# 32x32 diagonal blocks on GpSimd and two doubling levels in place of 16x16 blocks and three, in a gated delta-rule layer

## The diff under test

The blocks that GpSimd inverts become 32x32. There are 64 of them per item, each spread on two partitions (even and odd rows), so that a partition holds 16 rows of 32. The inversion has 31 steps of two operations in place of 15, with r rows and w columns in step s. The stages La, Lb, Xf, the masked copies blkO and the clearing of U's upper blocks (CL) go. Lc to Lf run twice per item, on 8 units (two chunks) at a time, each into 512 columns of a PSUM bank; Lc and Ld now load 64 columns of weights in place of 128, and Le and Lf keep 64. The copies behind them are made of 512 columns on part of the partitions. U is transposed once per item (Lt, four instructions of 32 partitions) in place of 128x512 twice per chunk. B is written by VectorE (BB0 to BB3, two instructions per chunk, its 32-column blocks permuted by AT) in place of GpSimd (E0 to E3). The identity that the inversion starts from comes by DMA from DRAM, the blocks of B are read with each block on two partitions, and the DMAs of store and placement stand behind those of the row parts and weights.

```diff
+C_EYE = C_END
+C_DRAM = C_EYE + SEQ
+AT = (0, 3, 1, 2)
+STEPS = 31
 
...
-        P0 Ra3 La0 P1 Lb0 Rb3 P2 Lc0 Rc3 Ld0 SK Le0 TV GR Lf0 E0 La1 Rb0 TK Lb1 E1 E2 Rc0 P3 Lc1 GT E3 Rd0
-        Ld1 P4 OT0 Le1 P5 La2 Lf1 Ra1 OT1 Lb2 OUT0 OUT1 Rb1 Lc2 OT2 OT3 Rc1 Ld2 Rd1 OUT2 OUT3 G0 Le2 G1 La3
-        Lf2 Ra2 SQ0 SQ1 Lb3 Rb2 SQ2 SQ3 QR1 Lc3 QK0 QK1 Ld3 QK2 Rc2 QK3 QR2 G2 Le3 QR3 Rd2 G3 Lf3""".split(),
+        P0 Ra3 P1 Rb3 Rc3 P2 SK TV GR E0 TK E1 E2 Lc0 P3 GT Ld0 E3 P4 Le0 OT0 P5 Lf0 OT1 Lc1 OUT0 Rb0 OUT1 Ld1
+        Rc0 OT2 Le1 Rd0 OT3 Ra1 OUT2 Lf1 Rb1 OUT3 Rc1 G0 Rd1 G1
+        Ra2 SQ0 SQ1 Rb2 SQ2 SQ3 QR1 QK0 QK1 QK2 Rc2 QK3 QR2 G2 QR3 Rd2 G3""".split(),
     act="""
-        P0 P1 Rb3 H0 Lc0 H1 SK Rc3 P2 Ro3 Le0 TV Lf0 E0 GS Rb0 TK E1 E2 H2 P3 Lc1 FS0 FS1 E3 P4 Le1 Rc0 H3
-        Ro0 Lf1 FS2 P5 FS3 Rb1 Lc2 H4 H5 Rc1 Le2 Ro1 SQ0 SQ1 G0 G1 Lf2 SQ2 SQ3 Lc3 Rb2 QR1 Rc2 Ro2 QR2 QR3
-        Le3 G2 G3 Lf3""".split(),
+        P0 P1 Rb3 H0 H1 Rc3 SK Ro3 P2 TV E0 GS TK E1 E2 H2 Lc0 P3 FS0 FS1 E3 P4 Le0 H3 FS2 P5 Lf0 FS3 Lc1
+        Rb0 H4 Rc0 Le1 Ro0 H5 Lf1 Rb1 Rc1 Ro1 G0 SQ0 SQ1 G1 SQ2 SQ3 Rb2 QR1 Rc2 Ro2 QR2
+        QR3 G2 G3""".split(),
     dve="""
-        Lt0 Lt1 Ra3 La0 Ca0 Cb0 Cc0 Lb0 Ca1 Cb1 Cc1 H0 H1 Ld0 Lt2 Lt3 SK Ca2 Cb2 Cc2 La1 Rs3 FN Lb1 GT Rd0
-        Ld1 H2 Ca3 Cb3 Cc3 OT0 La2 H3 OT1 Ra1 Rs0 Lb2 OUT0 OUT1 Ca4 OT2 Cb4 Cc4 OT3 Ca5 Cb5 Cc5 Ld2 H4 OUT2
-        Rd1 H5 Rs1 OUT3 La3 G0 Ra2 Lb3 G1 SQ3 CL QK0 QK1 Ld3 QK2 QK3 Rd2 Rs2 G2 G3""".split(),
+        Ra3 Ca0 Cb0 Cc0 Ca1 Cb1 Cc1 H0 H1 SK Ca2 Cb2 Cc2 Rs3 FN Lt H2 GT BB0 BB1 Ld0 BB2 BB3 Ca3 Cb3 Cc3 OT0 H3 OT1
+        OUT0 OUT1 Ld1 Rd0 Ca4 Cb4 Cc4 OT2 OT3 Ra1 Rs0 Ca5 Cb5 Cc5 H4 OUT2 OUT3 Rd1 H5 Rs1 G0 G1
+        Ra2 SQ3 QK0 QK1 QK2 QK3 G2 Rd2 Rs2 G3""".split(),
     pool="""
-        SK Rk0 Rk1 FN E0 E1 E2 E3 Rk2 IV0 IV1 IV2 QR1 QR2 QR3""".split())
-BACK = ("FN", "CL", "FS", "OT", "OUT")
+        SK Rk0 Rk1 FN Rk2 IV0 IV1 IV2 QR1 QR2 QR3""".split())
+BACK = ("FN", "FS", "OT", "OUT")
...
-        Xf, X32, X64 = sb("Xf", [P, SEQ]), sb("X32", [P, SEQ]), sb("X64", [P, HG * 64])
+        X32, X64 = sb("X32", [P, SEQ]), sb("X64", [P, SEQ])
         RY = sb("RY", [P, SEQ])
         S, o2 = sb("S", [P, SEQ]), sb("o2", [P, SEQ])
         Kh, OT = two("Kh", SEQ), two("OT", SEQ)
-        blkB, blkU, blkt = sb("blkB", [P, 16, 16]), sb("blkU", [P, 16, 16]), sb("blkt", [P, 64])
-        blkO = sb("blkO", [P, 16, 32])
+        blkB, blkU, blkt = sb("blkB", [P, 32, 32]), sb("blkU", [P, 16, 32]), sb("blkt", [P, 144])
...
-                    n = a.shape[1] // HG
-                    return [a[:, h * n:(h + 1) * n, :] for h in range(HG)]
-
-                def pair(b, h, o):
-                    return b[:, o + 64 * h:o + 64 * h + 64]
-
-                def la(n, p, c):
-                    wait(pe, C["t16"], n, c + 1)
...
+
+                def lc(n, p, c):
+                    wait(pe, C["tt"], n, 2)
                     wait(pe, C["xe64"], n, c)
-                    for h in range(HG):
-                        mm = pe.matmul(pair(bX, h, 0), heads(BP[p], c)[:, h, :], half(T, c, 0, 16)[h], start=True, stop=True)
-                    mm.then_inc(C["x16"].sem, 1)
-
-                def lb_(n, p, c):
-                    wait(pe, C["xm"], n, c + 1)
-                    wait(pe, C["uf"], n, c)
-                    if isinstance(n, int) and n == NI - 1 and c == NC - 1:
...
-
-                def lc(n, p, c):
-                    wait(pe, C["t32"], n, c + 1)
-                    for h in range(HG):
-                        mm = pe.matmul(pair(bX, h, 0), heads(BP[p], c)[:, h, :], half(T, c, 0, 32)[h], start=True, stop=True)
+                    for j in range(8):
+                        mm = pe.matmul(unit(bX, j, 64, 0, 64)[0:64], unit(BP[p], 8 * c + j, P, 64, P), unit(T32, 8 * c + j, 64, 0, 64),
+                                       start=True, stop=True)
                     mm.then_inc(C["x32"].sem, 1)
 
                 def ld(n, p, c):
                     wait(pe, C["xe32"], n, c + 1)
-                    for h in range(HG):
-                        mm = pe.matmul(pair(bZ, h, 0), heads(X32)[:, h, :], half(U[p], c, 1, 32)[h], start=True, stop=True)
+                    wait(pe, C["uf"], n, c)
+                    for j in range(8):
...
-                    for h in range(HG):
-                        mm = pe.matmul(bX[64:128, 64 * h:64 * h + 64], heads(BP[p], c)[:, h, 64:128], heads(T, c)[:, h, 0:64],
+                    wait(pe, C["tt"], n, 4)
+                    for j in range(8):
+                        mm = pe.matmul(unit(bX, j, 64, 0, 64)[64:P], unit(BP[p], 8 * c + j, P, 32, 96), unit(T64, 8 * c + j, 64, 0, 64),
                                        start=True, stop=True)
                     mm.then_inc(C["x64"].sem, 1)
 
                 def lf(n, p, c):
                     wait(pe, C["xe64"], n, c + 1)
-                    for h in range(HG):
-                        mm = pe.matmul(bZ[0:64, 64 * h:64 * h + 64], X64[:, 64 * h:64 * h + 64], heads(U[p], c)[:, h, 64:128],
+                    for j in range(8):
+                        mm = pe.matmul(unit(bZ, j, 64, 0, 64)[0:64], unit(X64, j, 64, 0, 64), unit(U[p], 8 * c + j, P, 64, P),
...
+                    if n == NI - 1 and c == 2:
+                        wait(pe, C["uf"], n, 2)
+                        pe.wait_ge(f_sum, 7)
+                        ones = cs[:, C_ONES:C_ONES + P]
+                        pe.matmul(bZ[:, 0:2], ones, sums[:, 0:2], start=True, stop=True)
+                        for j in range(2, 6):
+                            pe.matmul(bZ[:, 2:3], ones, sums[:, j:j + 1], start=(j == 2), stop=(j == 5))
...
-                    act.mul(halves(X32, 0, 0, 32), bX[:, 0:256].rearrange("p (g u) -> p g u", u=32), -1.0).then_inc(C["xe32"].sem, 1)
+                    x, y = (t.rearrange("p (j m u) -> p j m u", j=8, m=2) for t in (bX[0:64, :], X32[:, :]))
+                    act.mul(y[32:64, :, 0, :], x[32:64, :, 0, :], -1.0)
+                    act.mul(y[96:128, :, 1, :], x[0:32, :, 1, :], -1.0).then_inc(C["xe32"].sem, 1)
 
                 def le(n, p, c):
                     wait(act, C["x64"], n, c + 1)
-                    act.mul(X64[64:128, :], bX[64:128, 0:256], -1.0).then_inc(C["xe64"].sem, 1)
+                    act.mul(X64[64:128, :], bX[64:128, :], -1.0).then_inc(C["xe64"].sem, 1)
 
                 def lf(n, p, c):
                     wait(act, C["z64"], n, c + 1)
-                    act.copy(heads(U[p], c)[0:64, :, 64:128],
-                             bZ[0:64, 0:256].rearrange("p (h u) -> p h u", h=HG)).then_inc(C["uf"].sem, 1)
+                    u = U[p][:, 8 * c * P:8 * (c + 1) * P].rearrange("p (j t) -> p j t", j=8)
+                    act.copy(u[0:64, :, 64:128], bZ[0:64, :].rearrange("p (j u) -> p j u", j=8)).then_inc(C["uf"].sem, 1)
...
-                def la(n, p, c):
-                    wait(dve, C["x16"], n, c + 1)
-                    neg = cs[:, C_NEG:C_NEG + 64].unsqueeze(1).to_broadcast([P, HG, 64])
-                    dve.tensor_tensor(halves(Xf, 0, 0, 16).rearrange("p (h m) u -> p h m u", h=HG),
-                                      bX[:, 0:256].rearrange("p (h m u) -> p h m u", h=HG, m=4),
-                                      neg.rearrange("p h (m u) -> p h m u", m=4), ALU.mult).then_inc(C["xm"].sem, 1)
-
-                def lt(n, p, c):
...
-                    dve.transpose(T[:, c * SEQ:(c + 1) * SEQ], U[p][:, c * SEQ:(c + 1) * SEQ]).then_inc(C["t16"].sem, 1)
-
-                def lb_(n, p, c):
-                    wait(dve, C["z16"], n, c + 1)
-                    if isinstance(n, int) and n == NI - 1 and c == NC - 1:
-
-                        dve.tensor_scalar(thr, bZ[:, 256:259], 0.5 / (F * D), 0.5e-8, ALU.mult, ALU.add).then_inc(f_q, 1)
-                        dve.tensor_scalar(nthr, bZ[:, 256:259], -0.5 / (F * D), -0.5e-8, ALU.mult, ALU.add).then_inc(f_q, 1)
-                    dve.tensor_tensor(halves(U[p], c, 1, 16), bZ[:, 0:256].rearrange("p (g u) -> p g u", u=16),
-                                      halves(U[p], c, 1, 16), ALU.add).then_inc(C["u32"].sem, 1)
...
-                    dve.transpose(T[:, c * SEQ:(c + 1) * SEQ], U[p][:, c * SEQ:(c + 1) * SEQ]).then_inc(C["t32"].sem, 1)
+                def build_b(n, p, c):
+                    wait(dve, C["e"], n, c + 1)
+                    wait(dve, C["gr"], n, 1)
+                    wait(dve, C["x64"], n - 2, 2)
+                    def blocks(t):
+                        return t.rearrange("p h (b t) -> p h b t", b=4)
+                    b, pt = blocks(heads(BP[p], c)), blocks(heads(PT[p], c))
+                    g = blocks(gr[:, c * P:(c + 1) * P].unsqueeze(1).to_broadcast([P, HG, P]))
+                    dve.tensor_tensor(b[:, :, 0:4:3, :], pt[:, :, 0:2, :], g[:, :, 0:2, :], ALU.mult)
+                    dve.tensor_tensor(b[:, :, 1:3, :], pt[:, :, 2:4, :], g[:, :, 2:4, :], ALU.mult).then_inc(C["bp"].sem, 1)
+
+                def lt(n, p, _):
```

(182 more changed lines are left out.)

7 lines of the change are left out of this document (removed).

## The program it belongs to

```python
xn = layernorm(x)
qkv = silu(causal_dwconv(xn @ qkv_w.T, conv_w))      # 4 taps; q, k, v; k, v repeated 4 times
q = l2norm(q) * DK ** (-0.5);  k = l2norm(k)
alpha = exp(log_sigmoid(xn @ gk_w.T) / 16);  beta = sigmoid(xn @ b_w.T)
def step(S, (q_t, k_t, v_t, a_t, b_t)):
    S = S * a_t
    delta = (v_t - einsum('bhk,bhkv->bhv', k_t, S)) * b_t
    S = S + einsum('bhk,bhv->bhkv', k_t, delta)
    return S, einsum('bhk,bhkv->bhv', q_t, S)
o = scan(step, 0, ...)
s = (rmsnorm(o) * out_norm_w * silu(xn @ g_w.T)) @ o_w.T
return x + s * silu(bitlinear_ffn(xn, w1, w2, w3))   # ternary weights
```

## Where the time went without the edit

| | |
|---|---|
| median of 3 runs | 1419.6 us (1419.2 to 1424.59) |
| profiled execution: its own time, its span | 1419.61 us, 1417.8 us |
| busy, TensorE (matmul) | 1342.5 us, 95% of the span |
| busy, TensorE's weight loads | 1018.7 us, 72% |
| busy, VectorE | 953.8 us, 67% |
| busy, ScalarE | 622.3 us, 44% |
| busy, GpSimd | 557.1 us, 39% |
| granted TensorE clock, share of full speed | 0.971 |
| one loop body, from one start of GpSimd's product wk to the next (639.48 and 719.20 us) | 79.72 us |

### Profiler output for the unedited kernel

The page is one execution under the profiler, slowest core; times in us unless marked ns, Lnnn a source line. Parts: engine busy times, 40 slices in busy tenths (PEclk is TensorE's granted clock), DMA queues, the critical chain, the costliest instruction groups (busy, mean ns, idle before and its releaser), DMA issues. The chain is left out here.

```text
span 1417.8 us, 23478 instructions
## 1 busy us (share of the span) xinstructions
PE 1342.5 (95%) x8226; PEld 1018.7 (72%) x8226; DVE 953.8 (67%) x1824; ACT 622.3 (44%) x1333; POOL 557.1 (39%) x832
## 2 busy tenths in 40 slices
PE   4779999999999999999999999999999999998898
PEld 4447787787777777777777777777777777685565
DVE  5557676867767777777576767777677777565433
ACT  1434463625354554545363635454544545333111
POOL 4153453444435352617154444334362616250400
PEclk9789999989999999999899999999999999999999
DMA  3021101011111111111111111111111111210111
GB/s 121 19 54 25 44 23 43 17 34 39 39 39 39 39 31 46 24 53 24 46 31 24 34 35 40 37 39 38 39 34 44 24 53 24 71 53 0 35 33 52
DMA packets 98172, 54.54 MB, mean 38 GB/s; under 512 B 77388, under 2 KB 86796, under 8 KB 98060
## 3 DMA queue, kind: packets, MB, share of 16 engines
q1 hardware_dynamic: 98060, 53.09, 13.6%
HBM read 44.28 MB, written 8.78 MB: 37 GB/s over the span
## 5 line engine op out<-in xcount | busy, mean ns | idle before, releaser
L419 PE MATMUL bank<-xnT,wt 128*128 128x512 f32 x640 | 311.7, 611 | 5.5 <-DMA wt<-in_wa 4.3
L773 DVE SCALAR_TENSOR_TENSOR taps<-taps,cwt 128x511 f32<-128x511 f32 (+2 forms) x288 | 256.0, 890 | 6.3
L419 PEld LDWEIGHTS bank<-xnT,wt 128*128 128x128 f32 x640 | 113.5, 193 | 99.0 <-issue 86.7
L1026 POOL TENSOR_TENSOR QT<-QT,gr 128x512 f32<-128x512 f32 x48 | 61.0, 1270 | 234.6 <-PE bank L479 153.6
L1059 POOL TENSOR_TENSOR rk<-kx,nhalf 128x4 f32<-128x4 f32 x16 | 23.1, 1445 | 283.4 <-DVE kx L801 283.4
L1042 POOL TENSOR_TENSOR blkt<-blkB,blkU 128x15 f32<-128x15 f32 (+7 forms) x240 | 89.4, 373 | 106.5 <-DMA blkB<-diag 89.0
L1019 POOL TENSOR_TENSOR BP<-PT,gr 128x512 f32<-128x512 f32 x64 | 94.4, 1509 | 63.0 <-DVE gr L808 56.0
L495 PE MATMUL bank<-wot,OT 128*128 128x256 f32 x512 | 116.9, 381 | 0.4 <-DVE OT L908 0.4
L647 ACT ACTIVATE th<-taps 128x512 f32<-128x512 f32 x96 | 60.5, 630 | 114.6 <-DVE taps L773 114.6
L495 PEld LDWEIGHTS bank<-wot,OT 128*128 128x128 f32 x512 | 94.9, 190 | 12.4 <-DVE OT L908 0.6
L638 ACT COPY taps<-bank 128x512 f32<-128x512 f32 x96 | 56.1, 584 | 107.0 <-PE bank L419 81.1
(11 more groups left out here) (194 smaller groups left out, 2863.5 us busy)
## 6 DMA issues: line engine op xcount, KB each, us to landing
wt<-in_wa SPq DMA_DIRECT2D x33, 512.0 KB, 3.6
wot<-in_wo SPq DMA_DIRECT2D x16, 512.0 KB, 4.5
wt<-in_wa SPq DMA_DIRECT2D x17, 256.0 KB, 2.6
tri_d<-blkO SPq DMA_DIRECT2D x16, 256.0 KB, 2.0
U<-tri_d SPq DMA_DIRECT2D x128, 32.0 KB, 1.9
QT<-in_x SPq DMA_DIRECT2D x4, 512.0 KB, 5.7
diag<-BP SPq DMA_DIRECT2D x128, 16.0 KB, 1.7
blkB<-diag SPq DMA_DIRECT2D x16, 128.0 KB, 2.0
```

What stands on the lines that cost most here:

```text
L419: mm = pe.matmul(bank(name)[:, :], wt[:, t if t < 6 else t - 4, kk, :], xnT[:, kk, bass.ds((n // NG) * SEQ, SEQ)], start=(kk == 0), stop=( ...
L773: dve.scalar_tensor_tensor(a[:, d:SEQ], b[:, 0:SEQ - d], cwt[:, t, 3 - d:4 - d], a[:, d:SEQ], ALU.mult, ALU.add).then_inc(C["conv"].sem, 1)
```

## Expected

TensorE was taken to bound the loop, busy for 95% of the span; bodies of 71 to 73 us save about 125 us over 16, so 1419.6 - 125 = 1295 us, 8 times in 10 between 1248 and 1350 us.

## Timing with the edit

Run time went up by 6.3%.

The changed kernel takes 1511.4 us (median; 1508.0 to 1513.6) against 1421.9 us: 1.063 times the time before, 95% interval 1.059 to 1.066. It is slower, where faster was forecast.

What follows compares the result with a forecast made beforehand.

Steps and rivals of the forecast that it cites:

- The work taken away: TensorE's first-level products and halved Lc and Ld weights: 150 to 160 us less time, near 9.7 us of a body.
- Leaves a floor of 70 us per body: TensorE in the loop: after the removed work, 70 us per body remain as its lower bound.
- a body within 3 us of it: Loop body: late Q products hold ScalarE's last gates and the next projections for 1 to 3 us.
- The body of 79.72 us: Loop body before the change, taken as the base: 79.72 us with almost no gap on TensorE.
- 71 to 73 us per body: Loop body after the change: the forecast length, with 16 bodies saving about 125 us.
- The inversion: GpSimd: 62 operations of 0.56 us, 34 to 36 us in all, 21 us more, making Q products a little late.
- Nothing outside the loop changes: Start and end of the kernel: no change in time, so the saving comes only from the 16 bodies.
- The way to the other side: GpSimd operations run much longer: inversion some 48 us, body 83 us, 1470 us in all; slower given 0.09.

## Looking back

### Why the prediction was wrong

The main cause: the change took 161 us of work from TensorE, but with its rewritten lists, and without the products that had stood between dependent steps, TensorE was idle for 146 us more and lost another 108 us to the lower clock. Most of both comes in the full loop bodies (101 and some 76 us in thirteen of them), where together they exceed the gain of 9.3 us per body; the rest lies at the start and the end. With the lists of ScalarE and VectorE reordered around one wait, and all work as in the changed kernel, 1511 us became 1440 us. With GpSimd's scaled K moved and two unread products put into the stage of one-column products on top, it became 1391 us, 0.978 of the time before.

**The work taken away: right.** The prediction counted 150 to 160 us for the first level and the halved weights, near 9.7 us of a body; TensorE's work at full clock fell by 161 us, as an estimate from busy time and clock, and by 9.3 us in a full body. The two groups that got half the weights were forecast at 43.9 us each and took 37.4 and 38.3.

**"Leaves a floor of 70 us per body", and a body within 3 us of it: the step that failed.** It took TensorE to stay as full as before, and put the added waits at 1 to 3 us per body, all of them behind GpSimd's Q products. In place of that a body after has 8.8 us idle where one before had 1.06, and loses 5.5 to 8.2 us to the clock. The diff showed the largest wait. In ScalarE's new list the tanh H4 stands ahead of Rc0, the copy of the output of chunk 0; in VectorE's list the convolution taps that H4 needs stand behind the state copy Rd0; and TensorE's next product of the recurrence, Ra1, needs Rc0. That is a wait of 4.2 us per body, 63 us in all. Before, Rc0 stood ahead of H3, and products of the first level stood between the steps of the recurrence. I costed the diff's operations and did not walk its lists.

**The clock was left out.** In the changed kernel TensorE falls to 0.50 of its clock (1.2 of 2.4 GHz) in two places of the body: behind the 4.2 us wait, where Ra1 took 2.04 us in place of 1.02, and in the stage of the one-column products, where products of the first two doubling levels had stood between them before. Four unread products in the wait and two in the stage brought ten of thirteen full bodies to 1.00, and took 41 us off the time while adding work. That the clock is worth this much is shown. That exactly the removed products had held it is only argued from their place in the list, since they were not themselves put back, and neither they nor the unread ones held it always: with the removed products in place it fell in that stage in three of thirteen bodies, and with the six unread ones in three of thirteen as well. The Trainium skill (TensorE: Matmul & The Clock Gate, "HAM oscillation — how this bites in real kernels") describes waits between groups of matmuls that slow the next group in every turn of a loop; the 2.04 us behind the 4.18 us wait agree. The one-column stage, with gaps of 0.82 us at most after the change and none by the profile before it, is not the case that this section describes.

**The body of 79.72 us was not the typical one.** It was one of two bodies before that ran at 0.94 of the clock; ten of thirteen took 74.80 us at 1.00. From 74.80 us the same subtraction gives a floor of 65 us and not 70. The saving in the sum does not depend on it, since it is a difference per body, so this did not make the forecast wrong; but the 71 to 73 us per body that it gave, which the run with lists, scaled K and two unread products comes to (71.0 to 72.7 us), are met by luck. And the trace already held, in that difference of 4.9 us, the price of the lower clock in the one-column stage.

**The inversion: size nearly right, place wrong.** Forecast 34 to 36 us, measured 30.1 us. It was said to make the Q products late and to hold the next projections. Doing only 16 of its 31 steps changed the stretch from the first to the last Q product from 1203.4 to 1203.1 us. In the changed kernel the first Q product follows the inversion without a gap in some bodies, which looks like a limit and was none. GpSimd's long wait for the state product ahead of the inversion was none either: with the lists reordered, moving the scaled K that waits brought 1440.2 to 1437.1 us.

**"Nothing outside the loop changes" failed at the start.** There the first inversion has nothing to hide behind: the first body grew from 54.56 to 65.31 us, and with the short inversion it took 52.05 us.

**The way to the other side that was named** (operations on GpSimd far longer than the slope says, 48 us per inversion) was not it. The sign came out on that side by a way that was not listed.

What stays open: the other waits after the change (21 us for VT, 15 and 11 us at the doubling levels) were not taken away one by one, and the fastest run still has them, with 4.3 us idle in a body. The two reordered lists were not tried one at a time. The 16 us by which the part behind the last full body grew were not traced.

### What to carry to other kernels

When a change rewrites the order of in-order engines, follow each new neighbour in the lists: which stage now stands ahead of a copy that the busiest engine waits for, and what does that stage wait for? Work that is taken from a full engine may have been covering the time between two dependent steps, so count the cover with the gain. And when a busy engine gets idle, look at its granted clock by stretches before blaming the engine that grew: a cut of the grown engine's work by half tells quickly whether it is on the path.

### What the runs showed of the hardware that was not expected

TensorE's clock fell to 0.50 in a stage that is busy by the profile, at one-column products with gaps of 0.45 and 0.82 us, and stayed there through the 512-column products behind them (898 ns an instruction over the run, 617 ns with two unread products in the stage). No gap was needed: in three bodies of the kernel before, it fell in the same stage with TensorE busy throughout by the profile, and such a body took 1.7 to 4.9 us longer. Two unread 512-column products in the stage, of about 0.9 us each, were worth 46 us over the kernel (1437.1 to 1390.8 us; 44 us by the ratios to the kernel before).
